# Graph layer kernel: edge counting by masks on TensorE, weight folding and relation splitting moved into the preparation

## The diff under test

Counting: for each block, VectorE writes a bf16 mask of the edges in it into a ring of eight, and PE adds each mask, times a column that selects the block's row, into one PSUM bank of 50x425; one reduction then gives the counts. ScalarE counts nothing any more. Sixteen of the 49 source masks are made while the tile tables are spread, the other 33 after them. The large load of x goes out on ScalarE's queue. The gate and the three-way split of the relation table (now GpSimd and ScalarE), and the weight folding (PE and ScalarE), are done during the counting. The four first groups run with their early relation rows, and the run tables are computed between them. GpSimd's two memsets of the sums become ScalarE copies, one before the forward loop, one behind it. The square root of the degrees is no longer waited for ahead of the node stage.

```diff
 sync:
-            sp.dma_start(tiles(nodes[:, 0:(NB - 1) * C], NB - 1), x[0:(NB - 1) * P, :]...).then_inc(x_in, 16)
             sp.wait_ge(tail_zero, 1)
             sp.dma_start(nodes[0:LAST, ...], x[(NB - 1) * P:N, :]).then_inc(x_tail_in, 16)
+            sp.dma_start(tiles(rel_sb[0:RT, :], RK), rel...).then_inc(rel_in, 16)
...
 gpsimd:
+            for k in range(RK):
+                pool.tensor_tensor(rel_out[...], rel_sb[...], gate_wb[...], ALU.mult).then_inc(gate_terms, 1)
...
+            for k in range(2):
+                pool.wait_ge(rel_split, k + 1)
+                pool.tensor_tensor(rel_rest, (rel_rest if k else rel_out[0:RT, :]), rel_part[k],
+                                   ALU.subtract).then_inc(rel_rest_ready, 1)
-            pool.wait_ge(tables_ready, 3)
-            pool.memset(src_sum, 0.0).then_inc(src_sum_zero, 1)
-            pool.wait_ge(src_counted, 1)
-            pool.memset(acc0[:, :], 0.0).then_inc(acc0_zero, 1)
 scalar:
-            for n, b in enumerate(range(DST_ACT, NB)):
-                act.activation(junk_bf, block_bf, ACT.Sign, bias=odd[0:ER, b:b + 1], scale=-2.0,
-                               accum_out=cum_act[0:ER, b:b + 1]).then_inc(counted_act, 1)
...
+            act.wait_ge(src_in, 16)
+            act.dma_start(tiles(nodes[:, 0:(NB - 1) * C], NB - 1), x[0:(NB - 1) * P, :]...).then_inc(x_in, 16)
...
+            act.activation(gate[0:RT, :], gate_z[0:RT, :], ACT.Sigmoid, bias=gate_bb[0:RT, :]).then_inc(gate_ready, 1)
...
+            act.wait_ge(weights_in, 16 * (2 * B4 * B4 + 2))
+            (6 x act.mul(w_nat..., -1.0); copies of rel_part 1 and 2, upd_t, both_t, msg_bias)
+            act.activation(src_sum, iota_part[:, 0:1].broadcast_to([P, NBX * W0]), ACT.Copy, bias=0.0, scale=0.0
+                           ).then_inc(src_sum_zero, 1)
...
             keep_forward(ROUNDS - 1, DEEP - 1)
+            act.wait_ge(src_counted, 1)
+            act.activation(acc0[:, :], iota_part[:, 0:1].broadcast_to([P, NBX * W0]), ACT.Copy, ...).then_inc(acc0_zero, 1)
...
+            act.wait_ge(deg_dst_ready, 1)
+            act.activation(root_dst[:, :], deg_dst[:, :], ACT.Sqrt).then_inc(root_dst_ready, 1)
             for q in range(2):
                 act.wait_ge(early_rows_stored[q], 16 * PAIRS * STORES)
 vector:
-            for b in range(1, DST_ACT):
-                dve.tensor_scalar(work_a.bitcast(BF16)[:, 0:EC], block_bf, float(b), 0.0, ALU.is_lt, ALU.add,
-                                  accum_out=cum[0:ER, b:b + 1]).then_inc(counted, 1)
...
+            def count_mask(blocks, b, index):
+                if index >= MASKS:
+                    dve.wait_ge(mask_counted, index - MASKS + 1)
+                dve.tensor_scalar(mask[index % MASKS], blocks, float(b), None, ALU.is_equal).then_inc(mask_ready, 1)
+            for b in range(NB):
+                count_mask(block_bf, b, b)
...
+            dve.wait_ge(mask_counted, NB)
+            link(dve.tensor_reduce(starts[0:NBX, 2:3], bank[0][0:NBX, 0:HALF], AX_X, ALU.add))
...
+            for b in range(SRC_FIRST):
+                count_mask(src_block_bf, b, NB + b)
+            dve.wait_ge(tables_spread, 1)
...
+            for b in range(SRC_FIRST, NB):
+                count_mask(src_block_bf, b, NB + b)
+            dve.wait_ge(mask_counted, 2 * NB)
+            dve.tensor_reduce(runs[0:NBX, 2:3], bank[1][0:NBX, 0:HALF], AX_X, ALU.add).then_inc(src_counted, 1)
...
-            for m in range(DEEP):
+            early_onehots(0, 1, IN_FORWARD[0])
+            run_lengths()
+            forward(0, 0, peel=True)
+            run_selection()
+            forward(0, 1, peel=True)
+            run_tables()
+            for m in range(2, DEEP):
                 forward(0, m, peel=True)
-            (run tables, then gate, relation split and early_onehots of the first groups)
...
-            dve.wait_ge(root_dst_ready, 1)
-            dve.reciprocal(dst_scale[:, :], root_dst[:, :]).then_inc(dst_scale_ready, 1)
             (the reciprocal now stands behind the node stage)
 tensor:
+            def count_edges(into, b, index):
+                pe.wait_ge(mask_ready, index + 1)
+                for half in range(2):
+                    mm = pe.matmul(into[0:NBX, 0:HALF], pick[0:ER, NBX - b:2 * NBX - b],
+                                   mask[index % MASKS][:, half * HALF:(half + 1) * HALF], start=(b == 0 and half == 0),
+                                   stop=(b == NB - 1 and half == 1))
+                mm.then_inc(mask_counted, 1)
+            for b in range(NB):
+                count_edges(bank[0], b, b)
...
+            (source masks 0 to 15; transposes of w_nat; masks 16 to 31; fold matmuls; masks 32 to 48; bias fold)
...
             turn_onehots(0, 1)
+            spread_early_types(type_bank_forward, 0, 1, IN_FORWARD[0])
+            pe.wait_ge(rel_split, 3)
+            forward(0, 0, first=True, between=run_starts)
+            pe.wait_ge(run_starts_read, 1)
+            forward(0, 1, between=spread_runs)
...
             pe.wait_ge(run_added, G + 2)
-            pe.wait_ge(negated, 6)
-            (transposes, fold matmuls and bias fold, each waiting for copies on ScalarE)
```

More of the change, by code:

```diff
@@ L59, in build_gnn @@
     FAR = float(2 * NBX * P)
[L60 to L61 removed]
+    MASKS = 8
+    HALF = EC // 2
+    SRC_FIRST = 16
     EPS = 1e-5
@@ L122, in build_gnn @@
         cum = sb("cum", [P, NCUM], F32)
[L123 to L129, removed]
+        pick = sb("pick", [P, 2 * NBX], BF16)
+        mask = [acc0[0:ER, 3 * EC + k * HALF:3 * EC + (k + 1) * HALF].bitcast(BF16) for k in range(MASKS)]
+        block_bf = acc0[0:ER, 3 * EC + MASKS * HALF:3 * EC + (MASKS + 1) * HALF].bitcast(BF16)
+        assert EC % 2 == 0 and 3 * EC + (MASKS + 1) * HALF <= NBX * W0
         bucket = sb("bucket", [P, NBX], F32)
@@ L213, in build_gnn @@
         rel_rest = product[0][0:RT, 0:RK * W1]
+        rel_kept = acc0[:, HALF:HALF + RK * W1]
+        assert HALF + RK * W1 <= 2 * EC
+        fold_bank = bank[2]
         kept_forward = [product[q][:, 0:AT_ONCE * W1] for q in range(2)]
@@ new lines, in _ @@
+            act.dma_start(tiles(nodes[:, 0:(NB - 1) * C], NB - 1),
+                          x[0:(NB - 1) * P, :].rearrange("(b p) c -> p b c", p=P)).then_inc(x_in, 16)
+            act.wait_ge(descents_ready, 1)
+            act.activation(work_c[:, 0:EC - 1], work_b[:, 0:EC - 1], ACT.Relu, bias=0.0, scale=1.0,
+                           accum_out=cum[0:ER, NBX + 1:NBX + 2]).then_inc(disorder_counted, 1)
+            act.wait_ge(gate_terms, RK)
+            for k in range(RK):
+                here = rel_out[0:RT, k * W1:(k + 1) * W1]
+                act.activation(rel_kept[0:RT, k * W1:(k + 1) * W1], here, ACT.Copy, bias=0.0, scale=1.0,
+                               accum_out=gate_z[0:RT, k:k + 1]).then_inc(gate_lin, 1)
@@ new lines, in _ @@
+            act.wait_ge(gate_lin, RK)
+            act.activation(gate[0:RT, :], gate_z[0:RT, :], ACT.Sigmoid, bias=gate_bb[0:RT, :]).then_inc(gate_ready, 1)
+            act.wait_ge(gate_ready, 1)
+            for k in range(RK):
+                act.mul(rel_out[0:RT, k * W1:k * W1 + C], rel_sb[0:RT, k * C:(k + 1) * C], gate[0:RT, k:k + 1]
+                        ).then_inc(gated, 1)
+            act.copy(tiles(rel_out[0:RT, :], RK)[:, :, C:C + 1].rearrange("p k a -> p (k a)"), gate[0:RT, :]).then_inc(gated, 1)
@@ new lines, in _ @@
+            act.wait_ge(gated, RK + 1)
+            act.copy(rel_part[0], rel_out[0:RT, :]).then_inc(rel_split, 1)
+            act.wait_ge(weights_in, 16 * (2 * B4 * B4 + 2))
+            for m in range(2):
+                for o, c in ((0, 3), (1, 2), (2, 3)):
+                    p0, c0 = (o % 2) * CB, (2 * m + o // 2) * C + c * CB
+                    act.mul(w_nat[p0:p0 + CB, c0:c0 + CB], w_nat[p0:p0 + CB, c0:c0 + CB], -1.0).then_inc(negated, 1)
+            act.copy(upd_bias[:, :].rearrange("p (c b) -> p b c", b=B4),
+                     bias_raw[:, :].rearrange("p (b c) -> p b c", b=B4)).then_inc(upd_bias_ready, 1)
@@ new lines, in _ @@
+            for k in range(1, 3):
+                act.wait_ge(rel_rest_ready, k)
+                act.copy(rel_part[k], rel_rest).then_inc(rel_split, 1)
+            act.wait_ge(folded, 1)
+            for k in range(2):
+                act.copy(upd_t[:, k * C:(k + 1) * C].rearrange("p (c b) -> p b c", b=B4),
+                         fold_bank[:, k * C:(k + 1) * C].rearrange("p (b c) -> p b c", b=B4)).then_inc(fold_ready, 1)
+            act.wait_ge(folded, 2)
+            act.copy(both_t[:, :], fold_bank[:, :]).then_inc(fold_ready, 1)
@@ L701, in _ @@
                 indices0(0, q, peel=True)
+            type_column(0, 0, 1, 0, IN_FORWARD[0])
             copy_turned_onehot(1, 0)
+            copy_early_types(type_bank_forward, 1, IN_FORWARD[0])
             for m in range(DEEP):
                 forward(0, m, peel=True)
[L705 to L713, removed]
             with act.Fori(1, ROUNDS - 1) as k:
@@ L719, in _ @@
```

(82 more changed lines are left out.)

362 lines of the change are left out of this document (157 added, 205 removed).

## What the kernel has to compute

```python
def reference(x, src, dst, edge_type, edge_weight, rel, msg_w, msg_b, upd_w, upd_b, gate_w, gate_b):
    # layer 0: mean of weighted neighbour halves, both directions
    x_fwd = segment_sum(w * x[dst, :128], src) / clip(deg_src, 1)
    x_bwd = segment_sum(w * x[src, 128:], dst) / clip(deg_dst, 1)
    x = layernorm(x + concat([x_fwd, x_bwd]))
    # layer 1: relational messages, Clifford linear maps
    r = rel[edge_type]                                  # 500 relation rows
    m = linear(x[src] * r, msg_w, msg_b) * sigmoid(r @ gate_w.T + gate_b)
    m = m * max(deg_src[src] * deg_dst[dst], 1) ** -0.5
    h = linear(x + segment_sum(m, dst), upd_w, upd_b)
    return layernorm(x + h)
```

## The kernel as it stood

| what | value |
|---|---|
| time before, median of 3 (lowest to highest) | 3809.89 us (3806.81 to 3817.24) |
| profiled execution, time / span | 3825.57 / 3823.7 us |
| busy: PE, VectorE (DVE), GpSimd (POOL), ScalarE (ACT) | 77%, 71%, 68%, 38% |
| granted TensorE clock, mean | 0.97 |
| rows_by_source scatters, L563 | 880, 991 ns each |
| x gathers, L578 | 880, 955 ns each |
| scaled_nodes gathers, L597 | 880, 987 ns each |

### Its profile

How to read it: one execution, slowest core, us unless ns; L and a number is a source line. 1 busy time by engine, 2 the same in 40 slices (tenths; PEclk the granted TensorE clock), 3 DMA queues, 4 the chain that set the end, 5 groups by cost and what they waited for, 6 DMA issues and landing times.

```text
span 3823.7 us, 97787 instructions
## 1 busy us (share of the span) xinstructions
PE 2956.4 (77%) x23072; PEld 2512.3 (66%) x23073; DVE 2713.5 (71%) x8909; ACT 1454.6 (38%) x5396; POOL 2602.4 (68%) x2662
## 2 busy tenths in 40 slices
PE   1799999999999677778778777667666676667665
PEld 0688888888888566666666666455555555555544
DVE  7666666666666566666666666688888878788868
ACT  5465555655565344444444444321111111111113
POOL 2577777777777777777777777037777777777750
PEclk9899999999999899999999999899999999999988
DMA  4233333333332455555555556346666656566672
GB/s 117 71 106 103 106 103 103 105 103 106 103 105 104 121 142 144 141 143 143 140 143 144 139 143 130 56 122 175 174 174 180 173 170 179 169 175 174 174 129 67
DMA packets 375745, 506.40 MB, mean 132 GB/s; under 512 B 186608, under 2 KB 234296, under 8 KB 375596
## 3 DMA queue, kind: packets, MB, share of 16 engines
q0 software_dynamic: 98736, 234.36, 24.5%
q1 hardware_dynamic: 213625, 184.56, 17.1%
q10 hardware_dynamic: 63360, 87.21, 6.3%
HBM read 345.52 MB, written 160.33 MB: 132 GB/s over the span
## 4 chain that ended last, share of the span: by engine, by line
issue 27%; POOL 19%; SPq 17%; DVE 17%; DMA 10%; DVEq 4%; PE 4%; POOLq 0%; ACT 0%; ACTq 0%
POOL ring L578 16%; SPq L437 9%; SPq L387 6%; DMA records<-edge_records 5%; DVE acc L1336 5%; DVE ring L1311 3%; DVE onehot_w L1304 3%; DMA ring<-scaled_nodes,gather_idx 3%; POOL rows_by_source L563 2%; DVEq L387 2%; DVE product L1327 1%; PE bank L1687 1%; PE bank L1641 1%; DMA rows_by_source<-ring,scatter_idx 1%; DVE product L1322 1%
## 5 line engine op out<-in xcount | busy, mean ns | idle before, releaser
L597 POOL DMA_INDIRECT ring<-scaled_nodes,gather_idx x880 | 868.9, 987 | 435.2 <-issue 422.4
L563 POOL DMA_INDIRECT rows_by_source<-ring,scatter_idx x880 | 871.7, 991 | 306.2 <-issue 224.8
L1496 PE MATMUL bank<-rel_parts,acc 125*128 125x258 bf16 x7920 | 962.4, 274 | 106.3 <-DVE acc L1072 103.0
L578 POOL DMA_INDIRECT ring<-in_x_dram,gather_idx x880 | 840.4, 955 | 297.7 <-issue 284.5
L1496 PEld LDWEIGHTS bank<-rel_parts,acc 125*128 125x128 bf16 x7920 | 756.8, 98 | 252.9 <-DVE acc L1072 144.2
L1687 PE MATMUL bank<-product,onehot_w 128*128 128x257 f32 x1760 | 499.9, 408 | 368.8 <-DVE product L1322 361.6
L1687 PEld LDWEIGHTS bank<-product,onehot_w 128*128 128x128 f32 x1760 | 313.3, 198 | 464.1 <-issue 432.4
L1336 DVE TENSOR_TENSOR acc<-acc,bank 128x257 f32 x880 | 372.5, 423 | 114.7 <-PE bank L1687 37.1
L1174 DVE TENSOR_TENSOR acc<-acc,bank 128x129 f32 x880 | 255.5, 290 | 277.2 <-PE bank L1557 188.9
L835 ACT CAST gather_idx<-records 128x4 int32 (+1 forms) x220 | 43.3, 197 | 1018.5 <-DMA ring<-scaled_nodes,gather_idx 1018.5
L1072 DVE TENSOR_SCALAR acc<-types_early,iota_type 125x256 bf16<-125x256 bf16 (+1 forms) x1760 | 369.0, 283 | 26.9 <-ACT types_early L641 19.0
(11 more groups left out here) (223 smaller groups left out, 4223.6 us busy)
## 6 DMA issues: line engine op xcount, KB each, us to landing
ring<-early_relation_rows SPq DMA_DIRECT2D x220, 387.0 KB, 3.9
ring<-rows_by_source SPq DMA_DIRECT2D x220, 325.0 KB
early_relation_rows<-product ACTq DMA_DIRECT2D x220, 258.0 KB
early_relation_rows<-product ACTq DMA_DIRECT2D x220, 129.0 KB
records<-edge_records SPq DMA_DIRECT2D x880, 2.0 KB
rows_by_source<-ring,scatter_idx POOLq DMA_INDIRECT x880
ring<-in_x_dram,gather_idx POOLq DMA_INDIRECT x880
ring<-scaled_nodes,gather_idx POOLq DMA_INDIRECT x880
```

The lines of the kernel that those rows point to most:

```text
L563: pool.indirect_dma_start(row_dram, bass.IndirectOffsetOnAxis(ap=scatter_idx[m][:, s:s + 1], axis=0), out_rows[m][:, s * W0:(s + 1) * W0], ...
L578: pool.indirect_dma_start(xg[q][:, s * H:(s + 1) * H], None, x_halves, bass.IndirectOffsetOnAxis(ap=gather_idx[q][:, s:s + 1], axis=0)).th ...
L597: pool.indirect_dma_start(hg[q][:, s * W1:(s + 1) * W1], None, h_dram, bass.IndirectOffsetOnAxis(ap=gather_idx[q][:, s:s + 1], axis=0)).th ...
L1496: mm = pe.matmul(banks[t][:, 0:W1], early_onehot[q][:, c0:c0 + P], rel_part[part][:, k * W1:(k + 1) * W1], start=(part == 0 and k == 0), s ...
```

## Expected

The prediction took the kernel, where the change acts, as bound first by counting, then by GpSimd's scatters. It summed 19 + 26 + 11 = 56 us gained and forecast 3755 us, range 3738 to 3779.

## Timing with the edit

The kernel now needs 1.6% less time.

| | before | after |
|---|---|---|
| median | 3813.56 us (3806.81 to 3818.52, 4 runs) | 3752.7 us (3749.41 to 3756.09, 4 runs) |
| profiled execution, span | 3823.7 us | 3747.4 us |

The ratio is 0.9838, with a 95% interval of 0.9826 to 0.9849: the kernel is 60.9 us faster.

The account below looks back on a forecast made before the run.

Parts of the forecast that it names:

- The idle time of the scatters behind the fourth group: GpSimd's forward loop: the 31.8 us gap behind the first four groups closes but for about 6 us, 26 us gained.
- The wait ahead of the node stage: Between backward loop and node stage: VectorE's wait of 11.05 us for the fold and the root goes, 11 us gained.
- The first scatter 19 us sooner: Preparation: the first scatter comes at about 78 us instead of 97.0 us, 19 us earlier.
- 6 us for the destination counting: Preparation: destination counting, 28.4 us before, becomes 49 PE masks of 19 us plus a few us, 6 us gained.
- 8 us for the source counting: Preparation: 33 source masks take 13 us, 18 with the fold, where source counting took 26 before; 8 us gained.
- 5 us for VectorE's first small operation: Before the first group: this operation, 5.40 us beside GpSimd's clearing of acc0, no longer meets it, 5 us gained.
- sixteen source masks fit under the spread of the tables: Preparation: sixteen of the 49 source masks fit under the table spread, leaving 33 to take 13 us.
- the failed step: Preparation: the claim that the first scatter comes at about 78 us, 19 us earlier.
- the way to the other side: Counting: PE at half clock, 77 us for all masks, and first groups stalling; about 3817 us; within 0.3% had 0.04.
- the full pace of the forecast: Counting on PE: a mask of 850 columns costs about 0.39 us, so 49 masks take 19 us.

Follow-up runs that it names:

- two kernels that do the work of the changed one: The changed kernel with its tiles at the addresses of before (3747.45 us), and the changed kernel with its semaphores numbered as before (3746.57 us).

## Review

### Why the prediction of 3755 us was right, and which of its steps was wrong

The gain of 60.9 us (3813.6 to 3752.7) comes mainly from GpSimd's scatters running on without the pause behind the fourth group, 30 us. Some 15 us more come from a last loop that the change does not touch, 10 us from a wait ahead of the node stage, and 4 us from the earlier first scatter. The time came out as forecast partly by luck: the forecast had 19 us for the first scatter, which were not gained, and nothing for the last loop.

**The idle time of the scatters behind the fourth group: foreseen, and the largest part.** Once it runs, the forward loop is bound by GpSimd's scatters, which follow one another with pauses of 0.3 us. The prediction expected the pause of 31.8 us to close but for 6 us, 26 us gained. In the trace after the change the first scatter of the fifth group follows without a pause, and the way from the first scatter to it shrank from 52.8 to 22.9 us: 30 us gained. With only the early relation rows of the four groups put behind them again, the pause was 19.1 us and the kernel 12 to 18 us slower (3764.7 us; 3747.0 us is the mean of two kernels that do the work of the changed one). About 16 us are these rows. The other 14 us, by subtraction, are the relation split and the run tables, which no run put back alone.

**The wait ahead of the node stage: right as a wait, wrong as a gain.** The prediction took 11 us for the fold and the square root that VectorE no longer waits for between the backward loop and the node stage. The wait of 11.05 us is indeed gone, and the first gather of the node rows comes 9 to 10 us sooner, counted from the end of the backward loop. But the fold was not free in the preparation. With fold and root put back, the first scatter came 11.4 us sooner (81.9 instead of 93.3 us) and the wait of 11.7 us was back, and the time did not rise (3742.9 us). Of the 11.4 us 4.5 are the fold between the masks, and 6.2 the clearing on ScalarE that the fold copies hold back.

**The first scatter 19 us sooner: the step that failed.** It came 3.7 us sooner. The forecast was added up from 6 us for the destination counting, 8 us for the source counting and 5 us for VectorE's first small operation beside GpSimd's clearing of `acc0`. The destination counting ended 8 us sooner, and the last 33 source masks with the fold among them took 18.6 us, where 18 were forecast and the source counting took 26 before. What did not hold is that sixteen source masks fit under the spread of the tables. VectorE had written eight when the ring was full, and PE came to them only when it had spread the tables, at 43.5 us. The tables were read at 51.3 us, behind all sixteen, so that 7.8 us were lost there, and the source counting ended 8 us sooner in all and not 14.

The clearing of `acc0` did leave VectorE's way: the operation of 5.40 us now takes 0.17 us. But the kernel has a second clearing, of the source sums. On GpSimd it had run at 58.45 us beside the source counting, and the prediction did not follow it to ScalarE, where it stood 5.62 us ahead of the conversion of the first group's sources. VectorE waited 6.2 us for that, where GpSimd's clearing had held it 5.4 us, so that 1 us was lost and not 5 gained. Put ahead of the last fold copy, the same clearing left a wait of 0.7 us and a first scatter 4.2 us sooner. And from VectorE's start on the first group to the first scatter it now took 10.6 us instead of 6.9 us, with the types of the early rows and the run lengths in between; without these types the first scatter came 2.1 us sooner.

**The last loop, 14 to 17 us: not foreseen at all.** The prediction left the three loops at their old pace. The 880 gathers of the last loop took 1158 us, where they took 1172 to 1176 us before, with the same instructions. Addresses of the tiles, numbers of the semaphores, x's queue and the place of GpSimd's loops were each changed alone and did not matter. With 75 memsets of an unused tile, made while VectorE was waiting for its first input anyway, the kernel before fell from 3815.9 to 3799.8 us (ratio 0.9957, 0.9943 to 0.9972), and its last loop took 1155 us, where it took 1172 us with nine memsets on GpSimd instead. They put VectorE's last loop 74 instructions later in its program, about where the change puts it. The trace shows where the time lies: the body of this loop holds two groups, and VectorE's usual pause behind the jump back is 0.79 us in the kernel before and 0.67 us both with the 75 memsets and in the changed kernel, 0.12 us in each of 110 turns, 13 us. So this part is a by-product of how many VectorE instructions the new preparation has. By luck it made good what the failed step had promised: 30 + 4 + 10 + 15 are 59 us, where the forecast was 26 + 19 + 11, 56 us.

That PE might stay at half clock through all the masks, the way to the other side, came about in part only. The 98 masks took 43.6 us of PE in all, where 38 us follow from the full pace of the forecast and 77 us from half clock throughout. But just where PE took up the first source masks, from 43.4 to 48.7 us, the granted clock was 0.50, half speed, behind a spread of the tables at 0.50 too: sixteen mask halves took 5.3 us there, and the sixteen behind them 3.4 us at a clock of 0.96. That is some 2 us of the late reading of the tables, by an estimate from these two rows.

What is not settled: why the place of VectorE's loop changes the pause behind its jump back. The Trainium skill ("Runtime: NRT & Kernel Launch", section "Instruction fetch mechanics") says that an engine streams its instructions through a small memory that is refilled in blocks, and that a taken branch to a target outside the pages at hand stalls. That would fit a pause that depends on where the loop lies, but the traces do not bear it out as far as they show it: the two instruction queues carried 24 packets in the whole execution of the kernel before and 25 with the 75 memsets, far fewer than one for each of the 110 jumps back. The cause stays open.

### What to carry to other kernels

When a change takes work off one engine, follow that work to the queue where it now stands and look at what is behind it there: a clearing of 5.6 us held up nothing as long as it ran on GpSimd beside the counting, and 6.2 us of VectorE's time on ScalarE, because the first group's conversion came after it. Before work is called hidden under another step, look whether both need the same engine: sixteen masks did not fit under the spread of the tables, since PE had to do both. A pause of the bounding engine is the surest gain, and what fills it may be moved inside the loop that it interrupts. Before a gain of half a per cent is put down to a reordering, compare the time of the loops that the change left alone, and shift their place in the program in the kernel before: here that alone gave 0.4%.

### What was not expected of the hardware

- The place of a loop in VectorE's program is worth 16 us in 3816 (1172 against 1155 us for 220 groups, two to a turn; the pause behind the jump back 0.79 against 0.67 us); nine instructions more in GpSimd's program are worth nothing (ratio 1.0006).
- A VectorE operation on 128x4 elements took 5.40 us beside GpSimd's clearing of 6500 columns, and 0.17 us when it came again at 91.07 us with that clearing over. A mask took 2.15 us beside a GpSimd subtraction of 2.14 us, where eight took 2.40 us with GpSimd idle. But not every VectorE operation is held: those of the old counting, which also sum, took 1.04 us each beside GpSimd's other clearing, at 58.45 us, and behind it. ScalarE's clearing held none: nine masks beside it took 3.30 us, as they did without it. The Trainium skill ("SBUF — State Buffer", section "Who interferes with whom") says that VectorE and GpSimd share one pair of ports, held by one of them for a whole instruction, and that ScalarE waits on nobody. The traces agree on the holding for the two held operations above; whether ScalarE waits is not measured here.
- VectorE's mask of 850 bf16 columns took 0.3 us when nothing held it (2.40 us for eight), and PE, with 0.42 us a mask (0.36 us once it ran at its faster pace, 80 halves in 14.55 us), was the slower of the two.
